# One Mamba and mixture-of-experts block on eight cores: the bias of the outputs as its own step, the last expert and the last output by halves, and new instruction lists

**Trace summary.** How to read it: one execution, slowest core, us unless ns; L and a number is a source line. 1 busy time by engine, 2 the same in 40 slices (tenths; PEclk the granted TensorE clock), 3 DMA queues, 4 the chain that set the end, 5 groups by cost and what they waited for, 6 DMA issues and landing times.

```text
span 105.3 us, 1996 instructions; the slowest of 8 cores (104.5 to 105.3 us)
## 1 busy us (share of the span) xinstructions
PE 91.5 (87%) x572; PEld 78.8 (75%) x572; DVE 83.5 (79%) x274; ACT 59.9 (57%) x138; POOL 62.6 (59%) x102
## 2 busy tenths in 40 slices
PE   0496599998998989998979989789999979999890
PEld 0393396886896669975659968679998979999880
DVE  5679978999999979964771759589569999999921
ACT  5100666577399650425859254658996748397620
POOL 5127738791297699999539413330967549669600
PEclk9999755589999999999999999999999999999999
DMA  2598997100000000000000000000000000000101
GB/s 48 125 287 232 276 284 278 58 0 0 0 6 3 3 0 0 0 3 0 6 0 0 0 0 0 0 6 0 0 0 0 0 3 6 0 0 0 55 1 50
DMA packets 3726, 4.56 MB, mean 43 GB/s; under 512 B 386, under 2 KB 3075, under 8 KB 3460
## 3 DMA queue, kind: packets, MB, share of 16 engines
q1 hardware_dynamic: 3572, 4.30, 14.1%
q10 hardware_dynamic: 144, 0.13, 0.4%
HBM read 4.17 MB, written 0.26 MB: 42 GB/s over the span
## 4 chain that ended last, share of the span: by engine, by line
PE 30%; DVE 29%; POOL 14%; issue 10%; ACT 6%; DMA 5%; POOLq 1%; SPq 1%; DVEq 0%
PE bank L233 29%; DVE cv L830 6%; DMA xin<-in_xin 5%; POOL late L1241 4%; DVE stats L789 3%; ACT bank L740 2%; DVE h L819 2%; POOL rstd L1116 2%; POOL pick_r L1101 2%; DVE late L1053 1%; DVE bank L951 1%; DVE yt L957 1%; POOLq L130 1%; DVE mv L794 1%; ACT combB L733 1%
## 5 line engine op out<-in xcount | busy, mean ns | idle before, releaser
L1241 POOL TENSOR_TENSOR late<-late,tbc 128x512 f32<-128x512 f32 x12 | 15.5, 1288 | 8.6 <-DVE tbc L1068 8.1
L233 PE MATMUL bank<-w_hi,wexp_hi 128*128 128x256 f32 x64 | 19.2, 300 | 0.0
L233 PE MATMUL bank<-w_lo,wexp_hi 128*128 128x256 f32 x64 | 18.0, 281 | 0.3 <-DVE w_lo L994 0.3
L233 PE MATMUL bank<-w_hi,wexp_lo 128*128 128x256 f32 x64 | 17.9, 279 | 0.0
L740 ACT ACTIVATE bank<-bank,b1e_half 128x256 f32<-128x256 f32 x32 | 12.8, 445 | 5.0 <-PE bank L233 4.8
L1053 DVE SCALAR_TENSOR_TENSOR late<-bank,vec,combB 128x256 f32<-128x256 f32 x32 | 13.6, 475 | 1.1 <-issue 1.1
L233 PEld LDWEIGHTS bank<-w_lo,wexp_hi 128*128 128x128 f32 x64 | 12.0, 188 | 0.5 <-DVE w_lo L994 0.5
L233 PEld LDWEIGHTS bank<-w_hi,wexp_hi 128*128 128x128 f32 x64 | 12.0, 188 | 0.3 <-issue 0.2
L233 PEld LDWEIGHTS bank<-w_hi,wexp_lo 128*128 128x128 f32 x64 | 12.1, 188 | 0.1
L1245 POOL TENSOR_TENSOR wexp_lo<-late,wexp_hi 128x512 fp32r<-128x512 f32 x8 | 10.3, 1290 | 2.8 <-ACT wexp_hi L745 2.8
L1116 POOL TENSOR_TENSOR rstd<-var_e,minus_half 128x2 f32<-128x2 f32 x14 | 10.2, 730 | 1.2
(11 more groups left out here) (205 smaller groups left out, 242.1 us busy)
## 6 DMA issues: line engine op xcount, KB each, us to landing
late<-in_moe_w1T SPq DMA_DIRECT2D x2, 1024.0 KB, 10.7
xin<-in_xin SPq DMA_DIRECT2D x4, 128.0 KB, 5.8
wp<-in_in_projT SPq DMA_DIRECT2D x1, 322.0 KB, 5.6
wmod<-in_wmod SPq DMA_DIRECT2D x1, 256.0 KB, 8.1
w1m<-in_mlp_w1T SPq DMA_DIRECT2D x1, 256.0 KB, 10.5
w2m<-in_mlp_w2T SPq DMA_DIRECT2D x1, 256.0 KB, 9.1
out<-xb SPq DMA_DIRECT2D x2, 128.0 KB, 2.1
wmod<-in_wmod ACTq DMA_DIRECT2D x1, 128.0 KB, 2.7
```

The costliest lines, as they stand in the source:

```text
L233: mm = lambda o, l, r, start, stop: pe.matmul(o, l, r, start=start, stop=stop, skip_group_check=True)
L1241: tt(acc[:, m_, :, :], acc[:, m_, :, :], gg[:, n % RG, :, :], ALU.add).then_inc(S["acc_added"], 1)
```

**Starting point.**

| | before |
|---|---|
| time, median of 3 | 106.8 us |
| profiled execution: time, span of its slowest core | 107.06 us, 105.3 us |
| busy of the span: TensorE, VectorE, GpSimd, ScalarE | 87%, 79%, 59%, 57% |
| chain that ended last, by engine | TensorE 30%, VectorE 29%, GpSimd 14%, issue 10%, ScalarE 6%, DMA 5% |
| TensorE busy in 55 to 65, 65 to 75, 75 to 85 us | 9.62, 8.86, 9.41 us |
| a store of the output, issue to landing | 2.1 us (median of 2) |
| granted TensorE clock, cores 0 to 7 | 0.951, 1.0 six times, 0.951 |

**Task.**

```python
h = layernorm(x) * (1 + ca) + sa
x = x + ga * attn_ref(h, ...)        # a Mamba-2 layer with its residual, then a GELU MLP with its own
h = layernorm(x) * (1 + cb) + sb
x = x + gb * ffn_ref(h, Wg, W1, b1, Wo, bo)

def ffn_ref(x, Wg, W1, b1, Wo, bo):  # 8 experts, D = 128, H = 256; comb: weights of the two best experts, 0 elsewhere
    ...
    for e in range(E):
        a, b = jnp.split(jnp.einsum('btd,hd->bth', x, W1[e]) + b1[e], 2, axis=-1)
        g = a * jax.nn.sigmoid(b)
        eo = jnp.einsum('bth,dh->btd', g, Wo) + bo
        out = out + eo * comb[..., e:e + 1]
```

**Change tried.** The bias product leaves `end` and becomes a step `bias` of its own. The last output block uses two banks, one for each 128 tokens; its two adds and its two stores are separate. The last expert is weighed and multiplied by halves of its hidden features, with the tanh written to SBUF instead of to PSUM, and its product by Wo goes half by half. The lists of all four engines are new; shown are the start and end of TensorE's, the ends of ScalarE's and VectorE's, and the whole of GpSimd's.

```diff
     "tensor": """
...
-        moda 0 6, warm 0 4, warm 1 0, warm 2 7, warm 3 7, warm 4 7, warm 5 7, rowp 0 1, tapw 0 3, n1T 1 2, modb
...
-        seg 3 1, n2T 2 3, hid 0 4, hid 1 3, hid 2 5, hid 3 0, mlp 2 6, st 2 3, intra 3 7, n4T 2 6, inter 3 0,
-        logit 2 2, gates 0 5, values 0 3, yzT 3 1, values 1 7, combT 2 6, op 3 1, combB 0 0, combB 1 2, combB 2
-        0, gates 1 2, values 2 4, n2T 3 6, gates 2 1, hid 4 5, values 3 6, hid 5 3, hid 6 7, values 4 4, hid 7
-        2, mlp 3 3, gates 3 0, combB 3 7, gates 4 5, values 5 1, values 6 7, n4T 3 0, gates 5 6, logit 3 5,
-        gates 6 0, values 7 2, gates 7 5, combT 3 4, gates 8 3, values 8 1, combB 4 4, gates 9 7, values 9 6,
-        values 10 0, combB 5 2, values 11 4, values 12 5, combB 6 2, gates 10 3, gates 11 7, gates 12 6, values
-        13 0, gates 13 4, gates 14 3, combB 7 5, values 14 1, end 2 2, gates 15 0, values 15 6, end 3 4, direct
-        14 0, direct 15 4
+        warm 0 6, moda 0 7, warm 1 4, rowp 0 5, tapw 0 1, n1T 1 4, modb 0 3, n1T 2 6, dtp 1 5, dtp 2 6, convx 2
...
+        7, st 1 3, yzT 2 1, seg 2 5, op 2 1, cum 3 2, btm 3 1, xtm 3 0, seg 3 4, g 3 7, n2T 2 1, hid 0 6, hid 1
+        0, hid 2 2, st 2 7, hid 3 3, mlp 2 0, inter 3 1, intra 3 5, n4T 2 1, warm 2 3, warm 3 7, warm 4 2, logit
+        2 7, gates 0 3, yzT 3 1, values 0 2, combT 2 7, op 3 4, gates 1 0, combB 0 6, combB 1 5, gates 2 7,
+        values 1 6, values 2 4, n2T 3 2, values 3 5, hid 4 1, gates 3 6, hid 5 0, hid 6 3, hid 7 4, mlp 3 2,
+        values 4 7, combB 2 2, gates 4 4, combB 3 1, values 5 3, values 6 5, n4T 3 1, gates 5 6, logit 3 7,
+        gates 6 2, gates 7 7, values 7 1, gates 8 3, combT 3 0, values 8 5, values 9 4, combB 4 6, gates 9 0,
+        combB 5 1, combB 6 6, gates 10 7, gates 11 1, values 10 5, values 11 2, values 12 4, values 13 3, gates
+        12 5, values 14 7, bias 2 0, combB 7 6, gates 13 2, end 2 6, gates 14 6, gates 15 4, values 15 2, bias 3
+        0, end 3 7, direct 14 7, direct 15 4
     """,
     "scalar": """
...
-        ex 2, squares 3, yzT 3, combT 2, tanh 0, combB 0, combB 1, tanh 1, v 3, tanh 2, gelu 4, gelu 5, gelu 6,
-        combB 2, gelu 7, exps 0, tanh 3, combB 3, tanh 4, w 3, tanh 5, ex 3, tanh 6, tanh 7, combT 3, combB 4,
-        tanh 8, tanh 9, combB 5, tanh 10, tanh 11, combB 6, tanh 12, tanh 13, combB 7, tanh 14, tanh 15, gelus 1
+        w 2, ex 2, exps 0, squares 3, yzT 3, combT 2, tanh 0, combB 0, tanh 1, combB 1, tanh 2, v 3, gelu 4,
+        gelu 5, gelu 6, gelu 7, tanh 3, combB 2, tanh 4, combB 3, w 3, tanh 5, ex 3, tanh 6, combT 3, tanh 7,
+        tanh 8, combB 4, combB 5, tanh 9, combB 6, exps 1, tanh 10, tanh 11, tanh 12, combB 7, tanh 13, tanh 14,
+        tanh 15
     """,
     "vector": """
...
-        product 5, combT 3, product 6, weigh 7, weigh 8, product 7, product 8, weigh 9, product 9, weigh 10,
-        weigh 11, product 10, product 11, weigh 12, product 12, weigh 13, product 13, weigh 14, end 2, product
-        14, weigh 15, product 15, end 3
+        product 5, product 6, combT 3, weigh 7, product 7, weigh 8, weigh 9, product 8, product 9, weigh 10,
+        product 10, weigh 11, product 11, weigh 12, product 12, weigh 13, product 13, end 2, weigh 14, product
+        14, last 15, end 3
     """,
     "gpsimd": """
-        setup 0, rx 1, rx 2, rh 1, rh 2, rx 0, rh 0, rx 3, A 0, rh 3, w2m 0, lo 0, m1a 0, m1a 1, lo 1, behind 0,
-        rows 0, xde 0, behind 1, xde 1, Ddiag 0, dw 0, m1a 2, xb 0, pick 0, lo 2, Hd 0, m1a 3, xb 1, lo 3, wout
-        0, lo 4, ry 2, lo 5, Hd 1, r2 2, xde 2, Hd 2, q 2, lo 6, r4 2, lo 7, ry 3, r2 3, add 1, q 3, add 2, lull
-        0, r4 3, lull 3, add 3, add 4, add 5, wo 0, add 6, add 7, add 9, add 10, lull 1, add 11, lull 2, add 12,
-        add 13
+        setup 0, rx 1, rx 2, rh 1, rh 2, rx 0, rx 3, Ddiag 0, rh 0, rh 3, rows 0, A 0, m1a 0, behind 0, m1a 1,
+        behind 1, wo 0, xde 0, dw 0, lo 0, lo 1, lo 2, wout 0, Hd 0, m1a 2, m1a 3, xde 1, pick 0, w2m 0, ry 2,
+        Hd 1, lo 3, r2 2, Hd 2, xb 0, xde 2, xb 1, q 2, lo 4, lo 5, r4 2, lull 2, lo 6, ry 3, lo 7, r2 3, add 1,
+        q 3, add 2, lull 1, r4 3, lull 0, lull 3, add 3, add 4, add 5, add 6, add 7, add 9, add 10, add 11, add
+        12, add 13
     """,
 }
 
@@ -486,7 +487,7 @@
                 m.then_inc(S["combT_ps"], 1)
 
             def gates(n, bank):
-                product(n, 1, bank, "b_ps", ("g_ready", n + 1))
+                product(n, 1, bank, "b_ps", ("g_ready", n + 1) if n < E * MU - 1 else ("half_g", HK))
 
             def values(n, bank):
                 product(n, 0, bank, "a_ps", ("aw_ready", HK * (n + 1)))
@@ -520,29 +521,44 @@
                     m = mm(t[:, f * W:(f + 1) * W], pick_r[:, e + f, :], combT_sb[:, m_, :], f == 0, True)
                 m.then_inc(S["combB_ps"], 1)
 
+            def bias_(u, bank):
+
+                m_, last = u - PU, u == NU - 1
+                pe.wait_ge(S["bias_ready"], 1)
+                for c in range(CU):
+                    if last:
+                        t = take(pe, bank + c, ("out", u, c), ("o_ready", MU + c))[:, 0:D]
+                    elif c == 0:
+                        t = take(pe, bank, ("out", u, c), ("o_ready", 1))[:, 0:D]
+                    else:
+                        t = where["out", u, 0][:, cc(c)]
+                    mm(t, combT_sb[:, m_, cc(c)].bitcast(F32), bias[:, :], last or c == 0, False)
+
+            out_of = lambda u, c: where["out", u, c][:, 0:D] if u == NU - 1 else where["out", u, 0][:, cc(c)]
+
             def end(u, bank):
                 m_ = u - PU
                 pe.wait_ge(S["acc_added"], min((E - 1) * (m_ + 1), (E - 1) * MU - DIRECT))
                 pe.wait_ge(S["wo_ready"], 1)
-                t = take(pe, bank, ("out", u), ("o_ready", m_ + 1))
                 last = u == NU - 1
-                pe.wait_ge(S["bias_ready"], 1)
-                for c in range(CU):
-                    mm(t[:, cc(c)], combT_sb[:, m_, cc(c)].bitcast(F32), bias[:, :], c == 0, False)
                 for c in range(CU):
                     for k in range(HK):
-                        m = mm(t[:, cc(c)], acc[:, m_, k, cc(c)], wo[:, k, :], False, not last and k == HK - 1)
+                        m = mm(out_of(u, c), acc[:, m_, k, cc(c)], wo[:, k, :], False, not last and k == HK - 1)
                 if not last:
                     m.then_inc(S["wo_ps"], 1)
 
             def direct(n, bank):
 
-                pe.wait_ge(S["g_ready"], n + 1)
-                for c in range(CU):
-                    for k in range(HK):
-                        m = mm(where["out", NU - 1][:, cc(c)], gg[:, n % RG, k, cc(c)], wo[:, k, :], False, n == E * MU - 1 and k == HK - 1)
-                if n == E * MU - 1:
-                    m.then_inc(S["wo_ps"], 1)
+                last = n == E * MU - 1
+                if not last:
+                    pe.wait_ge(S["g_ready"], n + 1)
+                for k in range(HK):
+                    if last:
+                        pe.wait_ge(S["half_g"], k + 1)
+                    for c in range(CU):
+                        m = mm(out_of(NU - 1, c), gg[:, n % RG, k, cc(c)], wo[:, k, :], False, last and k == HK - 1)
+                        if last and k == HK - 1:
+                            m.then_inc(S["wo_ps"], 1)
 
             def warm(k, bank):
 
@@ -552,7 +568,7 @@
 
...
@@ -584,12 +600,17 @@
 
             def end(u):
                 m_ = u - PU
-                sp.wait_ge(S["o_ready"], m_ + 1)
-                sp.dma_start(out[m_ * W:(m_ + 1) * W, :].rearrange("(c p) d -> p c d", p=P), o[:, m_, :, :]).then_inc(S["o_stored"], 16)
+                if u < NU - 1:
+                    sp.wait_ge(S["o_ready"], m_ + 1)
+                    sp.dma_start(out[m_ * W:(m_ + 1) * W, :].rearrange("(c p) d -> p c d", p=P), o[:, m_, :, :]).then_inc(S["o_stored"], 16)
+                else:
+                    for c in range(CU):
+                        sp.wait_ge(S["o_ready"], m_ + c + 1)
+                        sp.dma_start(out[m_ * W + c * P:m_ * W + (c + 1) * P, :], o[:, m_, c, :]).then_inc(S["o_stored"], 16)
 
             for u in range(PU, NU):
                 end(u)
-            sp.wait_ge(S["o_stored"], 16 * MU)
+            sp.wait_ge(S["o_stored"], 16 * (MU - 1 + CU))
 
         @block.scalar
         def _(act):
@@ -737,7 +758,8 @@
                 act.wait_ge(S["b_ps"], n + 1)
                 for k in range(HK):
                     half = where["b_ps", n][:, k * W:(k + 1) * W]
-                    f(half, half, ACT.Tanh, bias=b1e_half[:, e, HK + k:HK + k + 1], scale=0.5).then_inc(S["tanh_ready"], 1)
+                    dst = half if n < E * MU - 1 else xs[:, k, 0, :]
+                    f(dst, half, ACT.Tanh, bias=b1e_half[:, e, HK + k:HK + k + 1], scale=0.5).then_inc(S["tanh_ready"], 1)
 
             def hi(e):
 
@@ -1067,15 +1089,36 @@
                         dve.wait_ge(S["acc_added"], done)
```

(70 more changed lines are left out.)

**Estimate beforehand.** Bounds: TensorE fed by GpSimd's sums at the end, and the first output block's chain with GpSimd's norms from 35 to 60 us. Tail 0.5 us won, lists 0.1 us lost: 106.4 us, range 105.4 to 107.4.

**Effect.** Change in run time: -1.8%.

| | after |
|---|---|
| time, median of 4 | 104.93 us (104.80 to 105.33); before 106.84 us (106.74 to 106.92) |
| ratio to the kernel before | 0.9823, interval 0.9800 to 0.9846 |
| profiled execution: time, span of its slowest core | 104.80 us, 103.1 us |
| spans of cores 0 to 7 | 102.2, 102.2, 103.1, 102.4, 102.1, 102.3, 102.9, 103.0 us |
| granted TensorE clock | 1.0 on all cores |

What follows compares the result with a forecast made beforehand.

Steps and rivals of the forecast that it cites:

- The tail: End of the kernel, behind the last expert product: hidden wait, shorter last add and half stores together win 0.5 us.
- the wait of 0.27 us before the biases: TensorE idle for the last sum; the two bias products no longer wait for it, which hides 0.27 us.
- the last add: Final add covers 128 columns because the first 128 tokens' add is hidden: 0.27 us for 0.42, 0.15 us less.
- The half stores: Two stores of the last output cost about what one does; perhaps 0.1 us won.
- the halves of the last expert: Last expert done by halves: wins nothing, its product ends before TensorE has done the five or so products ahead.
- The lists: New engine orders, acting from 35 to 60 us on the first output block's chain: 0.1 us lost in all.
- TensorE's gaps behind it: TensorE's idle time behind the norm of x4 can take in most of that norm's 0.6 us delay.
- The residues ahead of the norm: Two GpSimd weight residues, 1.27 us each, between q and the norm of x4 put that norm back about 0.6 us.
- The rival: Both first-output-block norms delayed, TensorE's full stretch 1 us later, gaps absorb nothing: 107.3 us; chance of slower 0.28.

**Why the prediction was wrong.**

**The tail, forecast at 0.5 us: right, in part by luck.** The new tail code with the old lists took 106.30 us for 106.92 us, by the ratio 0.57 us less. Of its terms, the wait of 0.27 us before the biases is gone, and the last add ends 0.33 us behind TensorE for 0.46 us. The half stores, of which 0.1 us was hoped, won nothing: 2.2 us from the last add to the end of the span, before and after. A term that the forecast did not have made up for it: the bias products start 0.16 us before the last expert product ends, as TensorE's records overlap where nothing is waited for (0.28 us each, 0.12 us apart). That the halves of the last expert win nothing agrees with the trace, where they are ready before TensorE gets to them; no run took them away alone.

**The lists, forecast as 0.1 us lost: wrong, and this is the step that failed.** The new lists with the old tail took 105.45 us for 106.92 us, by the ratio 1.49 us less. The prediction looked in the lists only for what could be late, two of GpSimd's weight residues of 1.27 us each ahead of a norm, and treated TensorE's gaps behind it (0.4, 1.1 and 0.6 us in three stretches of 10 us) as a reserve that takes in delays. It did not ask what made the gaps and whether the new lists take it away. TensorE is busy in nine tenths of those stretches and has expert products to do behind them, so a gap that is closed with work which has to be done anyway is time won.

**The main cause** of the 1.9 us, worth about half of them, is that the new lists leave TensorE less to wait for around the routing (the choice of the two best experts) of the first output block. From the transposes of n2, the normed input of that block's MLP, to the end of the last expert product TensorE took 46.2 us before and 45.35 us after on every core, 0.9 us less, for the same work and three small matmuls more that only fill a wait. Its waits between 58 and 70 us on core 5 went from 1.53 to 0.35 us. Two changes did that.

The first is the place of three operations of VectorE on the second output block (about 0.69 us each) and of one product of TensorE that feeds them. Before, they stood between w, the normed and scaled input of the experts, and the top-2 weights of the first block, on which TensorE's next steps wait; after, they are done ahead of n4, from which w is made, or in VectorE's wait for w. TensorE's waits for the low part of w and for the weights fell with it from 0.31 and 0.67 us to under 0.12 and to 0.35 us. The gain of the new lists needs this order: with only it put back, the changed kernel took 106.41 us for 104.93 us and the stretch 46.6 us. But about half of that loss is a wait of 0.61 us that the kernel before doesn't have, so the 1.4 us are not the order's share of the gain. And the order is not enough: put alone into the old lists, with its two side effects taken away, it left the stretch at 46.2 us. The second change is in TensorE's own list: a broadcast of weights (`combB 2`) that had waited 0.55 us for its bank comes later, behind expert products. The trace shows the wait gone, but no run took this change alone.

**The rest** of the gain is the tail's 0.57 us, of which the new lists alone already bring the wait of 0.27 us, and an earlier start: TensorE came to the transposes of n2 at 52.1 to 52.3 us with the old lists (means of eight cores, the kernel before and the new tail with old lists) and at 51.5 to 51.6 us with the new ones (three kernels). With the new lists only up to that point, GpSimd began the norm of x2 0.8 us sooner, 49.55 for 50.40 us. That the changed kernel with the old order (106.41 us) took as long as the new tail with the old lists (106.30 us) does not mean that the rest of the lists is worth nothing: it came to the transposes of n2 0.45 us sooner and lost 0.4 us behind them.

**The residues ahead of the norm, forecast as 0.6 us late: wrong.** The arithmetic set the new order on the old start, q at 57.0 us. The chain before it began 0.9 us sooner on core 5 (norm of x2 at 49.4 for 50.3 us; 0.7 us in the mean of the eight cores), the residues ended as the norm's input came, and the norm was released within 0.15 us of it.

**The rival, 107.3 us by a later start of TensorE's full stretch:** not what happened, but a reordering of this kind can do it. The same order of the three operations put into the old lists took 108.04 us, ratio 1.011. There the logits came while GpSimd made its last residue, and a subtraction of 16 columns took 0.94 us for 0.18 us; and on two cores of the profiled execution the granted clock fell to a mean of 0.72 from 62 to 68 us, behind a wait of 0.75 us. With three small matmuls in the wait and the residue moved behind the next norm, as the changed kernel has both, the ratio was 0.9965.

**What to carry to other kernels.**

Where one engine has work enough for the rest of the kernel, list its gaps and what ended each, and look in a new order first for what it does to those waits; a gap is a gain to be had before it is a reserve. Where an engine takes its work in list order, large operations of other work let into a chain of small ones (here 15 of 0.1 to 0.25 us) lengthen the chain, so they belong ahead of it or into its waits. A reordering is judged with its neighbours: the same swap was worth 1.4 us in one set of lists, 0.35% in another once two side effects were taken away, and cost 1.1% with them. And to compare two kernels, take two points between which the engine does the same work: between two others here, 5.75 and 5.76 us were equal by chance.

**What the runs showed of the hardware.**

**VectorE and GpSimd hold each other up.** A subtraction with two SBUF inputs on VectorE (128x16) took 0.94 us when it was issued 0.37 us into a GpSimd operation of 1.29 us, and ended with it; alone it took 0.18 us. The other way round, in the kernel before on core 5, GpSimd's residue issued at 62.24 us, in the middle of w_lo (two SBUF inputs, 62.10 to 62.51 us), took 1.42 us for 1.27 us. In the first case, the maximum just before the subtraction, with one SBUF input, was not held up though the residue ran (63.14 us, 0.24 us, as elsewhere). The Trainium skill has this on the page "SBUF — State Buffer", section "SBUF: two separate sides": the port pair shared by the two is an exclusive lock that whichever starts first keeps for its whole instruction. The trace agrees: the subtraction ended with the GpSimd operation, and in the other direction GpSimd's was longer by 0.15 us, of the 0.27 us that were left of VectorE's.

**TensorE's clock fell behind short waits, and only on some cores.** After the wait of 0.75 us the granted clock of two cores of eight was at 0.50 from 64 to 66 us (mean 0.72 from 62 to 68 us), and they lost 0.9 us; the others stood as long and stayed at 1.00. With three small matmuls in that wait all eight stayed at 1.00. In the run with the new lists only up to the first block's x2, after waits of 2.25 and 0.66 us, core 6 was at 0.50 from 54 to 60 us and core 4 from 56 to 58 us, while four others kept 1.00; core 6 took 10.9 us from the transposes of n2 to those of n4, those four 8.4 us.

**Half speed at a granted clock of 1.00.** Early in the changed kernel the cores differ. TensorE's timeline on core 5:

```profile
21.84 0.38 PE L271 MATMUL bank<-ident,cent 128*128 128x128 f32 x2
22.06 1.04 PE L234 MATMUL bank<-up,wp 128*128 128x259 f32 x4
```

and on core 2:

```profile
22.04 0.63 PE L271 MATMUL bank<-ident,cent 128*128 128x128 f32 x2
22.47 1.69 PE L234 MATMUL bank<-up,wp 128*128 128x259 f32 x4
```

though core 2's granted clock in that stretch is full:

```profile
21.00:24.00 3.00, 3.00 (x10) 2.29 (x10) 1.81 (x8) 1.30 (x3) 0.88 (x2) 1.00 0.00 0
```

The same transposes took 0.63 us for 0.38 us and the same products 1.69 us for 1.04 us; GpSimd's first scan mask came at 29.5 us on core 2 for 28.6 us on core 5, and the spans ended at 103.1 and 102.3 us. That these are the durations of the lower level is seen in the kernel before, on core 0, where the granted clock of 0.50 is on record:

```profile
12.00:22.00 10.00, 9.99 (x34) 8.10 (x35) 8.81 (x40) 5.77 (x15) 7.14 (x17) 0.50 0.62 197
...
16.39 2.08 PE L233 MATMUL bank<-um,wp 128*128 128x259 f32 x4
```

The transposes took 0.67 to 0.69 us there. The changed kernel has 2.07 us for the same product and 0.66 to 0.69 us for the transposes up to 19 us, on core 2 and on core 5, at a granted clock of 1.00 throughout; core 5 is fast from 21.8 us on, core 2 about 2 us later. So part of the slowest core's time was set here, and the granted clock doesn't tell it; the durations do.
